# A graph convolution with an FFN: each engine's order within a step is laid out anew, and a folding product is replaced by two additions

### Which function is being tuned?

```python
n = x.shape[0]                                   # 10000 nodes, 1024 features
loops = jnp.arange(n)
src = jnp.concatenate([edge_index[0], loops])    # 12500 given edges, loops among them, sorted by dst
dst = jnp.concatenate([edge_index[1], loops])
deg = segment_sum(ones, dst)
norm = rsqrt(deg)[src] * rsqrt(deg)[dst]
h = layernorm(x) @ W                             # W 1024 x 1024
gnn = relu(segment_sum(h[src] * norm[:, None], dst) + b)
x = x + gnn
P = layernorm(x) @ U1                            # 1024 x 256
H = gelu(P @ V1 + b1)                            # 256 x 64
x = x + (H @ U2) @ V2 + b2                       # 64 x 256, 256 x 1024
```

### Which lines change?

GpSimd does the low part of the transposed x of tile t - 2 right behind the residual of tile t - 1; before, it did that of tile t - 1 at the end of the step. On VectorE the statistics of tile t + 2 come ahead of `mix` of tile t + 1, the spread matrix is made later, the low part of y comes ahead of the neighbour rows, and `result` of tile t - 2 stands between the two bias additions of tile t. The hidden layer's partial sums (high and low parts of x in its columns, of the weights in its rows) were brought together by one addition and a product with a folding matrix; now two additions on VectorE do it, and the gelu reads SBUF and writes PSUM. On TensorE the order of the 48 products goes by pairs of k, `neighbours` comes after 8 products, `turn_y` after 17, `ffn_in` after 26, `turn_x` after 38, `ffn_out` after 42. The first two tiles have cuts of their own, and the filling step has products whose results aren't used (`warm_up`). VectorE's and GpSimd's preparations of the low part of W stand later. A new one-element buffer `pause` is written once a step. Declarations of buffers and semaphores are cut from the diff.

```diff
@@ -40,8 +40,8 @@
     YB = 2
     BIG = 1000.0
     ROOT = -256.0 / 3.0
-    LINKS = 9
-    CUTS = (12, 19, 36, 40)
+    LINKS = 8
+    CUTS = (8, 17, 26, 38, 42)
     WIN = 4
     FIRST = [min(max((CN * c + CN // 2 + P // 2) // P - WIN // 2, 0), NT - WIN) for c in range(CH)]
     PIECES = 5
...
         uv2_a = sb("uv2_a", [P, D], F32R)
         uv2_b = sb("uv2_b", [P, D], F32R)
         b1_t = sb("b1_t", [P, 1], F32)
-        h_sum = sb("h_sum", [P, P], F32)
-        h_t = sb("h_t", [P, P], F32)
+        h_two = sb("h_two", [P, 2 * P], F32)
+        h_lo, h_half = h_two[0:FF, :], h_two[FF:P, :]
+        fold = h_two[:, 0:P]
+        h_all = sb("h_all", [P, P], F32)
+        h_sum = h_all[FF:P, :]
         h_a = sb("h_a", [P, P], F32R)
         h_b = sb("h_b", [P, P], F32R)
         ident = sb("ident", [P, P], F32)
-        fold = sb("fold", [P, P], F32)
         below = sb("below", [P, P], F32)
         ones = sb("ones", [P, 1], F32)
...
@@ -463,6 +467,9 @@
                     tm, tj = tile(m, j, -1)
                     if exists(tm, tj):
                         residual(tm, tj)
+                    tm, tj = tile(m, j, -2)
+                    if exists(tm, tj):
+                        low_transposed(tm, tj)
                     tm, tj = tile(m, j, 1)
                     if over and exists(tm, tj):
                         general(tm, tj)
@@ -473,9 +480,6 @@
                     tm, tj = tile(m, j, 2)
                     if exists(tm, tj):
                         low_rows(tm, tj)
-                    tm, tj = tile(m, j, -1)
-                    if exists(tm, tj):
-                        low_transposed(tm, tj)
 
                 steps(pool, step)
 
@@ -483,13 +487,14 @@
             stage(0, 0)
             pool.wait_ge(g_zero, 3)
             gather_rows(0, 0)
-            for k in range(4, KC - 2):
-                split_low(k)
             pool.wait_ge(g_rest_zero, 1)
             gather_rows(0, 1)
+            pool.wait_ge(dinv_ready, 1)
+            split_low(4)
             pool.wait_ge(dinv_out, 16)
             for t in range(2):
                 gather_dinv(0, t)
+            split_low(5)
             pool.wait_ge(over_ready, 1)
             over = pool.value_load(over_i[0:1, 0:1], min_val=0, max_val=1)
             with pool.If(over < 1):
...
@@ -571,26 +576,26 @@
 
                 t = number(m, j)
                 act.wait_ge(h_ps, t + 1)
-                wait(act, h_folded, t)
-                act.copy(h_sum[:, :], ps_q[:, 0:P]).then_inc(h_parts, 1)
+                wait(act, h_summed, t)
+                act.copy(h_lo[:, :], ps_q[FF:P, 0:2 * P]).then_inc(h_parts, 1)
 
             def hidden(m, j):
                 t = number(m, j)
-                act.wait_ge(h_folded, t + 1)
-                wait(act, h_ready, t * 2)
-                act.activation(h_t[:, :], ps_q[:, H2:H2 + P], ACT.Gelu_apprx_tanh, bias=b1_t[:, :],
+                act.wait_ge(h_summed, t + 1)
+                wait(act, out_ready, t)
+                act.activation(h_t, h_sum[:, :], ACT.Gelu_apprx_tanh, bias=b1_t[FF:P, :],
                                scale=1.0).then_inc(h_gelu, 1)
 
             def hidden_high(m, j):
                 t = number(m, j)
                 act.wait_ge(h_gelu, t + 1)
                 wait(act, q_ps, t)
-                act.copy(h_a[:, :], h_t[:, :]).then_inc(h_hi, 1)
-                act.copy(h_b[0:FF, :], h_t[0:FF, :]).then_inc(h_ready, 1)
+                act.copy(h_a[0:FF, :], h_t)
+                act.copy(h_b[0:FF, :], h_t).then_inc(h_hi, 1)
 
             def step(m, j):
-                order = [(-2, hidden_parts), (1, high_part), (-2, hidden), (-2, hidden_high), (-1, normalise), (2, high_rows),
-                         (2, own_rows), (-1, transposed), (0, relu)]
+                order = [(1, high_part), (-2, hidden_parts), (-1, normalise), (-2, hidden), (-2, hidden_high), (2, high_rows),
+                         (-1, transposed), (2, own_rows), (0, relu)]
                 if isinstance(m, int) and number(m, j) == -1:
                     order = [(1, high_part), (2, high_rows), (2, own_rows)]
                 for shift, what in order:
...
@@ -742,10 +747,13 @@
             dve.wait_ge(magic_ready, 1)
             norms(2.0).then_inc(dinv_ready, 1)
 
-            dve.wait_ge(w_hi_ready, KC)
-            for k in range(KC - 2, KC):
-                dve.tensor_tensor(w_lo[:, k, :], w_stage[:, k % WB, :], w_hi[:, k, :].bitcast(F32),
-                                  ALU.subtract).then_inc(w_lo_top, 1)
+            def split_top():
+
+                dve.wait_ge(w_hi_ready, KC)
+                for k in range(KC - 2, KC):
+                    dve.tensor_tensor(w_lo[:, k, :], w_stage[:, k % WB, :], w_hi[:, k, :].bitcast(F32),
+                                      ALU.subtract).then_inc(w_lo_top, 1)
+
             def links(s, start):
 
                 done = [0]
...
@@ -764,9 +772,9 @@
                 dve.wait_ge(g_in[j], m * 16 + 16)
                 for h in range(2):
                     ins = dve.bn_stats(ln_st[:, 2, h, :], g_t[:, j, h * H2:(h + 1) * H2])
-                return ins
-
-            def coefs(m, j, measured=False):
+                ins.then_inc(measured, 1)
+
+            def coefs(m, j):
 
 
                 ft, fj = tile(m, j, -1)
@@ -776,26 +784,16 @@
                 start = (number(m, j) + 2) * LINKS
                 which = range(0 if ffn else 1, 3 if ahead else 1)
                 cols = slice(which[0], which[-1] + 1)
-                if measured:
-                    link = links(coef_link, start + 1)
-                    dve.wait_ge(coef_link, start + 1)
-                else:
-                    link = links(coef_link, start)
-                    if ahead:
-                        ins = statistics(am, aj)
-                    if exists(*tile(m, j, -2)):
-                        hidden_sum(*tile(m, j, -2))
-                    if ffn:
-                        dve.wait_ge(x1_ready, ft + 1)
-                        for h in range(2):
-                            ins = dve.bn_stats(ln_st[:, 0, h, :], x1_t[:, fj, h * H2:(h + 1) * H2])
+                if ffn:
+                    dve.wait_ge(x1_ready, ft + 1)
+                    for h in range(2):
+                        ins = dve.bn_stats(ln_st[:, 0, h, :], x1_t[:, fj, h * H2:(h + 1) * H2])
+                    ins.then_inc(f_measured, 1)
+                    dve.wait_ge(f_measured, ft + 1)
                 if ahead:
-                    wait(dve, nb_sum, t - B + 1)
-                if not measured:
-                    link(ins)
-                if ahead:
-                    dve.tensor_scalar(spread[:, aj, :], iota_1[:, :], nb_row[:, bass.ds(t, 1)], None,
-                                      ALU.is_equal).then_inc(spread_ready, 1)
+                    dve.wait_ge(measured, t + 1)
+                dve.memset(pause[:, :], 0.0)
+                link = links(coef_link, start)
                 for c in which:
                     ins = dve.bn_aggr(ln_mv[:, c, :], ln_st[:, c, :, :])
                 link(ins)
@@ -807,6 +805,9 @@
                                              ALU.mult).then_inc(f_coef, 1)
                 if ahead:
                     dve.wait_ge(d_in[aj], am * 16 + 16)
+                    wait(dve, nb_sum, t - B + 1)
+                    dve.tensor_scalar(spread[:, aj, :], iota_1[:, :], nb_row[:, bass.ds(t, 1)], None,
+                                      ALU.is_equal).then_inc(spread_ready, 1)
                     dve.tensor_scalar(g_sc[:, aj, :], ln_y[:, 2:3], 1.0 / ROOT ** 3, g_dinv[:, aj:aj + 1], ALU.mult,
                                       ALU.mult).then_inc(g_coef, 1)
                     dve.tensor_scalar(x_sc[:, aj, :], ln_y[:, 1:2], own_sc[:, bass.ds(t, 1)], None, ALU.mult)
...
@@ -825,24 +826,27 @@
 
                 t = number(m, j)
                 dve.wait_ge(h_parts, t + 1)
-                dve.tensor_tensor(h_sum[:, :], ps_q[:, P:2 * P], h_sum[:, :], ALU.add).then_inc(h_summed, 1)
+                wait(dve, h_gelu, t)
+                dve.tensor_tensor(h_half[:, :], ps_q[0:FF, 0:2 * P], h_lo[:, :], ALU.add).then_inc(h_halves, 1)
+                dve.wait_ge(h_halves, t + 1)
+                dve.tensor_tensor(h_sum[:, :], h_half[:, 0:P], h_half[:, P:2 * P], ALU.add).then_inc(h_summed, 1)
 
             def hidden_low(m, j):
                 t = number(m, j)
                 dve.wait_ge(h_hi, t + 1)
-                dve.tensor_tensor(h_a[FF:P, :], h_t[FF:P, :], h_a[FF:P, :].bitcast(F32),
+                dve.tensor_tensor(h_a[FF:P, :], h_t, h_a[0:FF, :].bitcast(F32),
                                   ALU.subtract).then_inc(h_ready, 1)
 
-            def add_bias(m, j):
-
-                t = number(m, j)
-                if isinstance(m, int) and t == 0:
-                    dve.wait_ge(b_all_in, 16)
-                wait(dve, x1_ready, t)
-                for h in range(2):
-                    cols = slice(h * H2, (h + 1) * H2)
-                    dve.wait_ge(z_ps, t * 2 + h + 1)
```

(119 more changed lines are left out.)

### Where does the old version spend its time?

The page is one execution under the profiler, slowest core; times in us unless marked ns, Lnnn a source line. Parts: engine busy times, 40 slices in busy tenths (PEclk is TensorE's granted clock), DMA queues, the critical chain, the costliest instruction groups (busy, mean ns, idle before and its releaser), DMA issues. The chain is left out here.

```text
span 1300.3 us, 21605 instructions
## 1 busy us (share of the span) xinstructions
PE 1250.3 (96%) x6530; PEld 1056.4 (81%) x6530; DVE 1058.3 (81%) x2782; ACT 704.9 (54%) x888; POOL 771.7 (59%) x590
## 2 busy tenths in 40 slices
PE   4689999999999999999999999999999999999994
PEld 4478888888888888888888888888888888888883
DVE  8878888888888888888888888888888888888852
ACT  3336555555555555555555555555555555555542
POOL 6556655666666556666665566666655666666432
PEclk9799999999999999999999999999999999999996
DMA  6212222222222222222222222222222222222101
GB/s 234 85 33 90 94 81 78 82 92 83 81 87 95 86 78 80 97 80 81 80 95 89 86 79 94 84 78 81 94 91 83 82 93 88 82 80 92 43 33 37
DMA packets 39959, 109.98 MB, mean 85 GB/s; under 512 B 12428, under 2 KB 13516, under 8 KB 39926
## 3 DMA queue, kind: packets, MB, share of 16 engines
q1 hardware_dynamic: 26022, 89.03, 18.5%
q0 software_dynamic: 13904, 20.55, 5.3%
HBM read 89.48 MB, written 41.00 MB: 100 GB/s over the span
## 5 line engine op out<-in xcount | busy, mean ns | idle before, releaser
L1058 PE MATMUL ps_z<-w_lo,yt_hi 128*128 128x512 f32 x1264 | 508.1, 402 | 0.0
L1058 PE MATMUL ps_z<-w_hi,yt_hi 128*128 128x512 f32 x1264 | 504.5, 399 | 2.5 <-DVE yt_lo L873 2.4
L1058 PE MATMUL ps_z<-w_hi,yt_lo 128*128 128x512 f32 x1264 | 495.6, 392 | 0.0
L411 POOL TENSOR_TENSOR gn_r<-shared,in_tile 128x1024 fp32r<-128x1024 f32 x79 | 189.0, 2392 | 354.5 <-issue 282.2
L1058 PEld LDWEIGHTS ps_z<-w_hi,yt_hi 128*128 128x128 f32 x1264 | 238.1, 188 | 55.4 <-DVE yt_lo L873 2.8
L1058 PEld LDWEIGHTS ps_z<-w_hi,yt_lo 128*128 128x128 f32 x1264 | 238.7, 189 | 47.1
L1058 PEld LDWEIGHTS ps_z<-w_lo,yt_hi 128*128 128x128 f32 x1264 | 239.0, 189 | 40.4
L418 POOL TENSOR_TENSOR xt_r<-shared,xt_r 128x1024 fp32r<-128x1024 f32 x79 | 190.3, 2409 | 112.6 <-ACT shared L568 112.6
L845 DVE TENSOR_TENSOR shared<-ps_z,shared 128x512 f32<-128x512 f32 x158 | 109.2, 691 | 125.7 <-PE ps_z L1058 125.7
L426 POOL TENSOR_TENSOR shared<-shared 128x1024 f32<-128x1024 f32 x79 | 189.3, 2396 | 0.0
L559 ACT ACTIVATE shared<-shared,f_bi,f_sc 128x1024 f32<-128x1024 f32 x79 | 98.3, 1245 | 116.3 <-DVE f_bi L806 116.3
(11 more groups left out here) (178 smaller groups left out, 1777.3 us busy)
## 6 DMA issues: line engine op xcount, KB each, us to landing
shared<-in_x SPq DMA_DIRECT2D x78, 512.0 KB, 3.2
out<-shared SPq DMA_DIRECT2D x78, 512.0 KB, 2.6
shared<-in_L_gnn_W SPq DMA_DIRECT2D x8, 512.0 KB, 3.6
shared<-in_x,idx_src POOLq DMA_INDIRECT x79, 4.3
g_dinv<-dinv_dram,idx_dinv POOLq DMA_INDIRECT x79, 3.1
shared<-in_L_ffn_U SPq DMA_DIRECT2D x1, 1024.0 KB, 7.1
shared<-in_L_ffn_V SPq DMA_DIRECT2D x1, 1024.0 KB, 10.7
shared<-in_L_gnn_b SPq DMA_DIRECT2D x1, 512.0 KB, 5.0
```

What stands on the lines that cost most here:

```text
L411: pool.tensor_tensor(gn_r[:, :], gn_t, gn_hi_t.bitcast(F32), ALU.subtract).then_inc(gn_lo, 1)
L1058: mm = pe.matmul(ps_z[:, h * H2:(h + 1) * H2], y_part, w_part, start=(k == 0 and part == 0), stop=last)
```

### What were the times without the change?

| quantity | value |
|---|---|
| median of three runs | 1302.37 us (1301.54 to 1303.12) |
| the profiled execution | 1301.74 us, span 1300.3 us, granted clock 0.984 |
| busy share of the span | TensorE 96%, VectorE 81%, GpSimd 59%, ScalarE 54% |
| one step: from GpSimd's residual at 600.85 us to the next one at 616.15 us | 15.30 us |
| TensorE idle from 80 to 110 us and from 1230 to 1245 us | 0.00 us |
| products of 128x512, mean of one | 392 to 402 ns, started every 0.23 us |
| last product of one tile starts | 613.19 us |
| VectorE's second bias addition of that tile starts | 613.62 us |
| VectorE idle ahead of the two bias additions, 400 to 1000 us | 62.0 us in 78 waits |
| TensorE busy, 40 to 50 us, 70 to 80 us, 1275 to 1290 us | 4.81, 6.70, 6.65 us |

### What did the forecast say?

TensorE was taken to bound the steady part, about 15.3 us in each of 79 steps. Steady gain 0 to 5 us, start 4 to 7 and end about 1 led to 1294 us, range 1277 to 1306.

### Did it help?

Change in run time: +3.7%.

With the change the kernel takes 1350.74 us (median of 4, 1349.88 to 1351.98) against 1302.74 us (1301.54 to 1303.54) for the kernel before: ratio 1.0373, 95% interval 1.0361 to 1.0385. Forecast were 1294 us and a gain.

What follows compares the result with a forecast made beforehand.

Steps and rivals of the forecast that it cites:

- removing the fold takes 0.23 us from a step: TensorE's steady part: products around the fold start 0.69 us apart, two pitches are 0.46; 0.23 us saved per step, 18 in all.
- VectorE's second small addition, the pause and the extra waits fit in its slack: VectorE in the steady part: these additions to its work were claimed to fit in its slack.
- GpSimd has slack: Steady part: TensorE is the bound, while VectorE, GpSimd and ScalarE have slack.
- TensorE waits 0.2 to 0.35 us for y: Transposes of y, each step: y ready 4.5 us into the step, TensorE there at 4.3 and loading weights a little before.
- The sum made of it: Steady part: the wait for y eats the fold's saving, leaving a gain between 0 and 5 us, or nothing.
- The start gains 4 to 7 us, the end 1: Start: warm-up products, W's low part moved back and first tiles' cuts give 4 to 7 us; end without fold, about 1.
- The other side, 1309 us: Wait for y 0.45 us or more, delays chaining through GpSimd's residual; step 15.5 us, kernel 1309 us; slower had chance 0.20.

Runs made afterwards that it cites:

- the three changed kernels: Against the changed kernel: GpSimd's pass over x halved, 1313.65 us; that plus x turned after 42 products, y after 18, 1292.01 us; GpSimd's old order, 1341.41 us.

### Why was the prediction wrong?

The prediction said 1294 us, in a range of 1277 to 1306, and a gain with a chance of 0.70; measured were 1350.7 us against 1302.7 us, 3.7% slower.

**The main cause.** In the changed kernel TensorE comes to the transposes of the FFN's x 1.4 us earlier in a step than before (11.0 us after VectorE's second bias addition instead of 12.4), while VectorE's low part of y, which must have read y's transpose from the same PSUM tile before TensorE may overwrite it, ends only 0.4 us earlier (11.5 instead of 11.9). TensorE waits 0.63 us there in every step. That closes a ring, a chain of work and waits that comes back to where it began one step later: VectorE's list (11.5 us) and TensorE's rest of the step (4.5 us), 16.0 us together, where the kernel before took 15.3 us with TensorE never idle. Opened on TensorE's side (x transposed after 42 products instead of 38) the kernel takes 1328.7 us, opened on VectorE's side (low part of y ahead of the hidden layer's two additions) 1328.8 us.

Behind it lies a second ring of 15.7 us without TensorE: VectorE's coefficients and neighbour rows, ScalarE's queue up to the relu, GpSimd's residual. It is longer than a step of the kernel before, since the low part of y and the two additions now stand ahead of the neighbour rows. What both rings share is a hold of 0.44 us: GpSimd's low-part pass now runs beside VectorE's coefficients, and an addition of 3 elements per row takes 0.51 us instead of 0.17. With half of that pass left out and nothing else changed the kernel takes 1313.7 us, with the first ring opened as well (x transposed four products later, y one) 1292.0 us. So of the 59 us between 1350.7 and 1292.0, 37 go with the hold alone, and 22 with the opened ring alone.

The Trainium skill, SBUF — State Buffer, Who interferes with whom, says that a VectorE instruction in a 2-port mode and a GpSimd instruction contend for a shared pair of ports, that whichever comes first has it for its whole length, and that the other is blocked; it counts `tensor_scalar` among the operations that can enter such a mode. The traces agree: the addition, a `tensor_scalar`, ended 0.03 to 0.04 us after the pass, and took 0.17 us in the three changed kernels where the pass was over before it. That the addition was in such a mode is not shown by itself.

**Step by step.**

- *TensorE's rows follow without a gap, so removing the fold takes 0.23 us from a step.* Right as a price. With the waits taken away (half of GpSimd's pass left out, x transposed four products later and y one) steps outside the loop take 15.05 us against 15.32 us. Wrong as a gain: before, the low part of y was ready only 0.5 us ahead of TensorE's transposes of x, and the change moved TensorE to this point 1.4 us earlier. The prediction never compared the two.
- *VectorE's second small addition, the pause and the extra waits fit in its slack.* This is the step that failed: they lengthened the path that set the step. VectorE's idle time before (62 us in 78 waits) lay ahead of the bias additions, behind the low part of y. What counts is the path from the second bias addition to the low part, and that had no slack: it holds the two additions (0.77 us from the start of the first to the low part), the pause, and the hold of 0.44 us. With these two additions moved behind the low part of y, and nothing else changed, the kernel fell from 1350.7 to 1328.8 us. What the second addition or the pause costs by itself is open, since no run takes either out. An idle time elsewhere in the step was taken as slack, where a deadline was to be read.
- Left out of the prediction: the change takes the neighbour rows (0.8 us) and the hidden layer's small low part (0.3 us) from ahead of the low part of y. But only 0.4 us of those 1.1 arrived, since the additions and the hold came in.
- *GpSimd has slack.* It has, and still it held VectorE: its pass over the low part of x has the same length as before (2.39 us) but another neighbour in time. The prediction had no term for this, and it is worth 37 us.
- *TensorE waits 0.2 to 0.35 us for y, since the statistics stand ahead of mix.* The mechanism was right, the size a little large: y was transposed 0.15 us late. And it was not what set the time: with y transposed one product later and nothing else changed the kernel took 1351.7 us. The sum made of it was off as well: 0.23 us saved less 0.2 to 0.35 waited, in 79 steps, is between 2 us gained and 9 lost, and not 0 to 5 gained.
- *The start gains 4 to 7 us, the end 1.* The first product starts 1.6 us earlier (57.6 instead of 59.2 us) and the second one finds the full pitch of 0.23, where eleven products at 0.43 were needed before. By the first transposes of x that was gone: they start at 90.0 us, and at 89.7 in the kernel before. At 74.94 us the second tile's products had to wait 3.31 us for VectorE's bias addition, after which thirteen of them came at 0.43; before, a wait of 3.30 us at 77.75 was followed by five products at 0.43 or nearly so. From the last such transposes to the end it is 15.9 us, 1.0 less than before. So the end was right and the start was not.
- *The other side, 1309 us, by way of GpSimd's residual, VectorE's coefficients and the transposes of x.* This names VectorE's coefficients and the transposes of x, where the time was lost, and the residual's way is that of the second ring. But it was to be set off by a wait for y of 0.45 us or more, with a step of 15.5 us; the wait was 0.15 us and the step 16.0. TensorE waited at the transposes of x for the low part of y, which this way doesn't hold: x itself was ready 1.4 us before. Its direction came out, by another mechanism. The measured time also lies far above the stated range, whose upper end was 1306 us.

### What carries over to other kernels?

When one engine bounds a kernel, an instruction taken from it pays only as far as the nearest ring through the other engines: follow each buffer that two engines hand to each other, and compare, from one common event in the step, when the one releases it and when the other will come for it. An order in a step is a set of such deadlines, and moving one engine's instructions towards such a deadline can cost more than removing one of them saves. Before a pass of an engine with slack is given a new place in the step, look at what runs beside it, for it may hold a neighbour that has none.

### What did the runs show of the hardware?

An addition of 128x3 elements on VectorE took 484 to 523 ns in the loop with GpSimd's 128x1024 subtraction beside it, and 169 to 171 ns otherwise, and in the first case it ended 0.03 to 0.04 us after that subtraction. Beside the same subtraction the statistics of 128x512 kept their 0.69 us each and the aggregation of the statistics its 0.35 us for three, so not every VectorE operation is held. GpSimd's indirect DMAs didn't hold the addition either: with half of the pass left out it ran at 609.84 us in 0.17 us, while GpSimd was at one (609.62 to 610.66 us).

On TensorE the second product after eight transposes started 0.31 to 0.32 us after the first, where the pitch is 0.23, and so it was in every kernel; with FFN output products right behind the transposes of x it was the second of these that came 0.32 to 0.34 us after the first.
